# A graph network on one core: POOL prepares and checks the index blocks, and a group's window covers 40 nodes

### What is the reference?

```python
h = maximum(layernorm(x), 0)
agg = segment_sum(edge_attr, dst, 6250) / maximum(counts, 1)      # 64 wide
x = x + relu(concat([agg, h]) @ W1 + b1) @ W2 + b2                # 320 -> 512 -> 256
h = maximum(layernorm(x), 0)
neigh = segment_sum(h[src], dst, 6250) / maximum(counts, 1)       # 256 wide
x = x + h @ w_self.T + b_self + neigh @ w_neigh.T
```

### What was edited?

WIN is 40 instead of 48. The masks (`late`), the float copies and the subtractions of the six index blocks are made by POOL right after it has issued their fetches; the masks go to `below` and `spare` instead of to three other tiles, and the one fused operation of VectorE becomes two of POOL. The check whether the keys lie in their windows is computed by POOL once VectorE has copied them; instead of a reduction over its 432 columns and two additions, TensorE sums all columns over the partitions in two products, and VectorE's last row sum runs over 438 values instead of 5. The transposes of the index blocks (`near_transposes`) stand ahead of the last outer products instead of behind them.

```diff
@@ -55,7 +55,7 @@
     REST = N - TF * P
     TN = TF + 1
     U = T // 2
-    WIN = 48
+    WIN = 40
     NW = -(-N // WIN)
     SLOTS = 6
     PARTS = 3
@@ -218,7 +218,8 @@
         ln0 = sb("ln0", [P, 6, T], F32)
         viol = sb("viol", [P, 11], F32)
         limit = sb("limit", [P, 2], F32)
-        noplace = sb("noplace", [P, NK + 1], F32)
+        noplace = sb("noplace", [P, NK + TWICE], F32)
+        more_places = noplace[:, NK:NK + TWICE]
         wstart = sb("wstart", [P, 1], F32)
         relw = sb("relw", [P, CH], F32)
         tot = sb("tot", [T, 1], F32)
@@ -345,6 +346,7 @@
         s_h1 = sem("s_h1")
         s_near = sem("s_near")
         s_nearin = sem("s_nearin")
+        s_nearkey = sem("s_nearkey")
         s_neartr = sem("s_neartr")
         s_nearsrc = sem("s_nearsrc")
         s_rows = sems("s_rows_", RING)
@@ -620,6 +622,32 @@
                     pool.indirect_dma_start(gidx[0:GR, k, b, :], None, v.rearrange("(e a) -> e a", a=1),
                                             bass.IndirectOffsetOnAxis(ap=gstart[:, b:b + 1], axis=0)).then_inc(s_near, 16)
 
+
+            late = [below[0:GR, k, :] for k in range(2)] + [spare[0:GR, b * SL:(b + 1) * SL] for b in range(GB - 2)]
+            for b in range(GB):
+                pool.tensor_scalar(late[b], iota16[0:GR, :], gshift[:, b:b + 1], -NOKEY * 8, ALU.is_lt, ALU.mult)
+            pool.wait_ge(s_near, 16 * 2 * GB)
+            pool.drain()
+            pool.tensor_copy(gidxf[0:GR, 1, :, :], gidx[0:GR, 1, :, :])
+            for b in range(GB):
+                pool.tensor_scalar(gidxf[0:GR, 0, b, :], gidx[0:GR, 0, b, :], gnode0[:, b:b + 1], None, ALU.subtract)
+            pool.drain()
+            for b in range(GB):
+                ins = pool.tensor_tensor(gidxf[0:GR, 0, b, :], gidxf[0:GR, 0, b, :], late[b], ALU.add)
+            ins.then_inc(s_nearin, 1)
+
+
+            out_of = spare[:, 0:GB * GR]
+            pool.wait_ge(s_nearkey, 1)
+            pool.tensor_scalar(out_of, nearkey, 1.0 - GW, None, ALU.add)
+            pool.drain()
+            pool.tensor_tensor(out_of, out_of, nearkey, ALU.mult)
+            pool.drain()
+            pool.tensor_scalar(out_of, out_of, 0.5, NOKEY, ALU.is_gt, ALU.mult)
+            pool.tensor_scalar(more_places, cntN[:, DT:DT + TWICE], NOKEY, None, ALU.mult)
+            pool.drain()
+            pool.nop().then_inc(s_nopl, 1)
+
             with pool.If(in_places(pool)):
                 pool.wait_ge(n_table, 16 * U)
                 pool.wait_ge(s_nearsrc, 1)
@@ -1124,7 +1152,9 @@
 
                     pe.wait_ge(s_x1[0], U // 2 + 1)
                     pe.wait_ge(s_nopl, 1)
-                    pe.matmul(bank[6][0:1, 0:NK + 1], ones[:, 0:1], noplace[:, :], start=True, stop=True).then_inc(s_noplp, 1)
+                    pe.matmul(bank[6][0:1, 0:NK + TWICE], ones[:, 0:1], noplace[:, :], start=True, stop=True)
+                    pe.matmul(bank[6][0:1, NK + TWICE:NK + TWICE + GB * GR], ones[:, 0:1], spare[:, 0:GB * GR], start=True,
+                              stop=True).then_inc(s_noplp, 1)
 
                 def couples(t, s):
 
@@ -1182,8 +1212,8 @@
                 for s in range(ST):
                     couples(0, s)
                     if s == 1:
+                        near_transposes()
                         all_outer(U // 2, 0)
-                        near_transposes()
                     if s == 5:
                         count_noplace()
                 with pe.If(in_places(pe)):
@@ -1579,39 +1609,11 @@
                                                 twice(n, k).unsqueeze(2).broadcast_to([P, SC, size // 2, 2]), ALU.is_equal)
                     ins.then_inc(s_one, 1)
 
-                def near_in():
-
-                    dve.wait_ge(s_near, 16 * 2 * GB)
-                    late = [spare[0:GR, b * SL:(b + 1) * SL] for b in range(GB - 2)] + [unreached[0:GR, 0:SL], layer1[0:GR, 0:SL]]
-                    dve.drain()
-                    for b in range(GB):
-                        dve.tensor_scalar(late[b], iota16[0:GR, :], gshift[:, b:b + 1], -NOKEY * 8, ALU.is_lt, ALU.mult)
-                    dve.tensor_copy(gidxf[0:GR, 1, :, :], gidx[0:GR, 1, :, :])
-                    dve.drain()
-                    for b in range(GB):
-                        ins = dve.scalar_tensor_tensor(gidxf[0:GR, 0, b, :], gidx[0:GR, 0, b, :], gnode0[:, b:b + 1],
-                                                       late[b], ALU.subtract, ALU.add)
-                    ins.then_inc(s_nearin, 1)
-
                 def near_out():
 
                     dve.wait_ge(s_neartr, 1)
-                    dve.tensor_copy(nearkey, bank[7][:, 0:GB * GR])
+                    dve.tensor_copy(nearkey, bank[7][:, 0:GB * GR]).then_inc(s_nearkey, 1)
                     dve.tensor_scalar(nearsrc, bank[5][:, 0:GB * GR], 0.0, None, ALU.max).then_inc(s_nearsrc, 1)
-                    dve.drain()
-                    out_of = spare[:, 0:GB * GR]
-                    dve.scalar_tensor_tensor(out_of, nearkey, 1.0 - GW, nearkey, ALU.add, ALU.mult)
-                    dve.drain()
-                    dve.tensor_scalar(out_of, out_of, 0.5, NOKEY, ALU.is_gt, ALU.mult)
-                    dve.drain()
-                    dve.tensor_reduce(noplace[:, NK:NK + 1], out_of, AX.X, ALU.add)
-                    dve.drain()
-
-                    for t in range(DT, DT + TWICE):
-                        dve.scalar_tensor_tensor(noplace[:, NK:NK + 1], cntN[:, t:t + 1], NOKEY, noplace[:, NK:NK + 1], ALU.mult,
-                                                 ALU.add)
-                        dve.drain()
-                    dve.nop().then_inc(s_nopl, 1)
 
                 last = U // 2
                 mean_by(last, 0)
@@ -1623,7 +1625,6 @@
                 ln1(last - 1, 0)
                 ln1(last - 1, 1)
                 one_hots(0, 1)
-                near_in()
                 one_hots(0, 2)
                 low_part(last - 1, 0)
                 one_hots(0, 3)
@@ -1638,7 +1639,7 @@
                 dve.wait_ge(s_loT, NK)
 
                 dve.wait_ge(s_noplp, 1)
-                dve.tensor_reduce(viol[0:1, 1:2], bank[6][0:1, 0:NK + 1], AX.X, ALU.add)
+                dve.tensor_reduce(viol[0:1, 1:2], bank[6][0:1, 0:NK + TWICE + GB * GR], AX.X, ALU.add)
                 dve.drain()
 
                 dve.tensor_scalar(flag[0:1, 1:2], viol[0:1, 1:2], NOKEY * (P * (DB * SL + GB * GR) - E), 1.0, ALU.not_equal,
```

### Where does the old version spend its time?

How to read it: one execution, slowest core, us unless ns; L and a number is a source line. 1 busy time by engine, 2 the same in 40 slices (tenths; PEclk the granted TensorE clock), 3 DMA queues, 4 the chain that set the end, 5 groups by cost and what they waited for, 6 DMA issues and landing times.

```text
span 1155.3 us, 30141 instructions
## 1 busy us (share of the span) xinstructions
PE 1062.2 (92%) x11940; PEld 787.8 (68%) x11940; DVE 786.0 (68%) x1849; ACT 491.0 (42%) x957; POOL 525.8 (46%) x503
## 2 busy tenths in 40 slices
PE   3699899999999986999999999999899999999997
PEld 3677777777887764667666667665666766666665
DVE  6878888888846667667566566665566766766661
ACT  4535565332225445344344344443334444434341
POOL 3111111110015642776666666665567666667510
PEclk9899999999999997999999999998999999999999
DMA  8777665666542211333333333332233333333300
GB/s 253 242 216 215 200 166 173 176 178 177 185 137 85 62 34 52 91 93 92 87 92 89 88 91 94 95 96 73 72 90 92 90 98 89 96 92 93 88 28 20
DMA packets 72631, 132.19 MB, mean 114 GB/s; under 512 B 12414, under 2 KB 32594, under 8 KB 72492
## 3 DMA queue, kind: packets, MB, share of 16 engines
q1 hardware_dynamic: 51820, 75.25, 21.7%
q0 software_dynamic: 20672, 55.00, 17.0%
HBM read 117.25 MB, written 12.95 MB: 113 GB/s over the span
## 4 chain that ended last, share of the span: by engine, by line
PE 79%; DVE 7%; issue 4%; ACT 3%; another core or an unknown queue 3%; DVEq 2%; DMA 1%; SPq 0%; ACTq 0%
PE bank L1146 33%; PE couples L1139 10%; PE bank L1165 8%; PE couples L1287 8%; PE bank L1001 6%; PE bank L1014 4%; PE bank L998 2%; PE bank L1177 2%; PE bank L1157 2%; PE couples L1292 2%; PE couples L955 1%; DVE oreg L1418 1%; DVE oreg L1576 1%; ACT areg L778 1%
## 5 line engine op out<-in xcount | busy, mean ns | idle before, releaser
L1146 PE MATMUL bank<-hreg,areg 128*128 128x512 f16 x1862 | 461.6, 385 | 3.5 <-issue 3.5
L631 POOL DMA_INDIRECT wide<-h_table,aggn x332 | 358.8, 1081 | 223.2 <-PE couples L1139 109.5
L778 ACT ACTIVATE areg<-couples 128x784 bf16<-128x784 f32 x304 | 249.2, 824 | 388.3 <-PE couples L1139 310.9
L1146 PEld LDWEIGHTS bank<-hreg,areg 128*128 128x128 bf16 x1862 | 240.8, 144 | 101.8 <-issue 9.4
L1576 DVE TENSOR_TENSOR hids<-iota,kreg 128x1024 bf16<-128x1024 f16 (+1 forms) x304 | 177.5, 625 | 130.7 <-PE couples L1139 103.7
L1576 DVE TENSOR_TENSOR oreg<-iota,kreg 128x1024 bf16<-128x1024 f16 (+1 forms) x304 | 176.9, 623 | 39.0 <-PE couples L1139 28.9
L1287 PEld LDWEIGHTS couples<-oreg,kreg 128*64 128x64 f32 x3232 | 129.2, 143 | 51.5 <-issue 38.7
L1287 PE MATMUL couples<-oreg,kreg 128*64 128x48 f32 x3232 | 136.4, 228 | 26.5 <-DVE oreg L1418 15.6
L599 POOL TENSOR_TENSOR xr<-xr,b2bc 128x512 f32 x25 | 33.2, 1329 | 208.6 <-ACT h0buf L721 208.6
L1418 DVE TENSOR_TENSOR oreg<-iota,wide 128x384 f32<-128x384 f32 x202 | 124.5, 617 | 4.2 <-issue 1.1
L1139 PEld LDWEIGHTS couples<-oreg 128*128 128x128 bf16 x1216 | 68.5, 98 | 59.0 <-DVE oreg L1576 20.1
(11 more groups left out here) (179 smaller groups left out, 1102.8 us busy)
## 6 DMA issues: line engine op xcount, KB each, us to landing
kreg<-in_edge_attr_dram SPq DMA_DIRECT2D x202, 256.0 KB, 3.0
h_table<-hreg SPq DMA_DIRECT2D x25, 256.0 KB
xr<-in_x_dram SPq DMA_DIRECT2D x6, 1024.0 KB, 6.8
wide<-h_table,aggn POOLq DMA_INDIRECT x332
out_dram<-hbuf SPq DMA_DIRECT2D x38, 128.0 KB
out_dram<-h0buf SPq DMA_DIRECT2D x10, 128.0 KB
wide<-in_L_gnn_W_dram SPq DMA_DIRECT2D x2, 512.0 KB, 8.7
hids<-h_table,aggn POOLq DMA_INDIRECT x64
```

The costliest lines, as they stand in the source:

```text
L631: pool.indirect_dma_start(near_rows(n % RING, w), None, table, bass.IndirectOffsetOnAxis(ap=nearsrc[:, k:k + 1], axis=0)).then_inc(s_rows[ ...
L778: act.activation(step.rearrange("p (a k) -> p a k", a=2), cpl[s % 2][:, :, 0:BC * KEYS], ACT.Copy).then_inc(s_adj, 1)
L1146: ins = pe.matmul(bank[4 + par], adj[:, par, :, h], htab[:, h, :], start=(h == 0), stop=(h == TN - 1))
```

### What were the times without the change?

| what | us |
|---|---|
| median of 3 runs | 1147.36 |
| the runs | 1147.1, 1147.36, 1165.86 |
| the profiled execution, its time | 1157.36 |
| the profiled execution, its span | 1155.3 |
| TensorE busy | 1062.2 (92%) |
| VectorE busy | 786.0 (68%) |
| ScalarE busy | 491.0 (42%) |
| GpSimd (POOL) busy | 525.8 (46%) |
| one-hots of the edge stage (L1418, VectorE), 202 | 124.5, 617 ns each |
| additions of 128x512 f32 by POOL (L599), 25 | 33.2, 1329 ns each |

### What was expected?

TensorE was taken to bound the edge stage, busy 34.84 of 36 us. Savings of 3 to 6 (one-hots), 2 to 4 (products) and 1 to 2 us (handover) were summed to 6 to 12 less: 1138 us, range 1126 to 1149.

### Did it help?

About level: a run takes 0.44% more time than it did.

| | us |
|---|---|
| before, median of 42 runs | 1152.98 |
| changed kernel, median of 42 runs | 1157.52 |
| ratio, with its 95% interval | 1.0044 (1.0026 to 1.0063) |
| profiled execution of the changed kernel, its time / its span | 1159.49 / 1156.4 |

The changed kernel is slower by 0.44%, about 5 us; the forecast was 1138 us. As a ratio it was 0.992, which would be 1143.6 us here. The edge stage did become shorter. The handover between the layers became longer by more.

The account below looks back on a forecast made before the run.

Parts of the forecast that it names:

- The window, in the edge stage: Edge stage, up to about 322 us: width 40 shrinks VectorE's one-hots, 3 to 6 us back; TensorE's products, 2 to 4.
- The 2 to 4 us put down to TensorE's own products: Edge stage: a group's 24 products shrink from 48 to 40 columns, but their time was not expected to follow columns.
- The f32 ones: TensorE's f32 products in the edge stage: they seemed held by their weight loads, so fewer columns would save little.
- The handover: Between the layers: VectorE gives up the check and masks made in otherwise waiting time; the chain shortens by 1 to 2 us.
- The strongest way to the other side: Handover: POOL finishes late, transposes ahead of outer products hold TensorE 5 us, window gives nothing; 1152 us, no separate chance.
- The row that was at hand: POOL's 1.33 us for 512 elements, used to price each of the check's three passes over 432 elements at about 1.1 us.
- The check: Handover: POOL checks in three passes of about 1.1 us each; TensorE gets the counts near 445 instead of at 445.97.

### Why was the prediction wrong?

**The main cause.** The change is two changes. The window of 40 nodes alone made the kernel faster by 0.56% (ratio 0.9944, 0.9909 to 0.9979), the work moved to POOL and the new order of TensorE's queue alone made it slower by 1.06% (1.0106, 1.0067 to 1.0145), which is 12.2 us. Together that is 1.0049, and 1.0044 was measured. The loss lies in the handover between the layers: from VectorE's first one-hot for the count matrix to the first dense product it took 32.86 us before and 45.98 after. TensorE reached the transposes of the index blocks and stood for 8.47 us, because POOL had the blocks ready only 17.1 us after its last fetch, and the last outer products, for which VectorE waited 12.00 us, were queued behind those transposes. With the preparation put back on VectorE, and all else as changed, that stop was 0.56 us and the handover 37.13 us.

VectorE's first one-hot does not lie equally far from the end of the edge stage in all profiles, so here is a second count, from the start of the last one-hot of the edge stage to the first dense product, one profile of each kernel:

| kernel | us | against before |
|---|---|---|
| before | 129.6 | |
| window of 40 alone | 128.0 | -1.6 |
| all of the change but the window | 142.0 | +12.4 |
| changed | 141.3 | +11.8 |
| changed, preparation back on VectorE | 131.4 | +1.8 |
| changed, outer products ahead of the transposes | 135.2 | +5.6 |
| changed, check back on VectorE | 140.3 | +10.7 |
| changed, without POOL's first drain | 141.3 | +11.7 |

The gain of the window lies for the most part ahead of this stretch. By both counts the preparation on POOL is the main cause: back on VectorE it gives back 8.9 us of the handover, 10.0 us by the table. The order of the queue alone gives back 5.1 or 6.1 us, which are a part of the same loss and not a further one. The check is the minor part, with 1.3 or 1.1.

**The window, in the edge stage: the forecast was 5 to 10 us, and 6.4 us was measured.** The interval of the measured gain is 2.4 to 10.5 us. The reason given was half right. That the one-hots shrink and that TensorE waits for them less was right: they went from 0.55 to 0.48 us, and the last of the 202 started at 321.4 and 324.2 us in the two profiles with 48 nodes, at 317.2 to 319.9 in the six with 40. TensorE's waits for the one-hots fell from 13.3 to 9.8 us between 30 and 322 us. The 2 to 4 us put down to TensorE's own products all but did not show: the 24 products of a group take 0.57 us with 48 columns and 0.57 with 40, and the quickest quarter of the groups in the trace at most 575 and 569 ns, which makes 1.2 us over 202 groups. The f32 ones were said to be held by their weight loads, which have the same 64 columns in both kernels. No run changed the weight columns, so this stays an inference. The Trainium skill, "TensorE: Matmul & The Clock Gate", section "LDWEIGHTS (loading the stationary operand)", says that a load's time goes by the columns of the weights; the trace agrees as far as the loads of 64 columns took 138 ns each with 48 moving columns and 141 with 40.

**The handover: the forecast was 1 to 2 us less, and it became 13.1 us more. This is the step that failed.** The sum priced the check's three passes on POOL, and had no term at all for the masks, the copy, the subtractions and the additions there; they were taken as free because VectorE had made them in time it would otherwise have waited. They were free on VectorE: there the six masks, the copy and the six fused subtractions ended 3.5 us after they began, while it waited for TensorE's first count product. On POOL they took 4.2 us for the masks, 5.8 for the copy and subtractions and 2.5 for the additions, and a further 4.4 in which POOL stood. TensorE came to the transposes at 427.2; what reached beyond that, 8.47 us, hid behind nothing.

**The strongest way to the other side was named, and was the right mechanism: POOL late, transposes ahead of the outer products, TensorE held up by 5 us.** It was given too small a size (8.47 us; 11.02 with the window of 48) and no chance of its own, and its time, 1152 us, lies outside the stated range of 1126 to 1149. As a ratio to the 1147.36 that it was counted from it is 1.004, which is what was measured, but by luck: it set 5 us for the loss and nothing for the window, where the POOL part cost 12.2 us and the window gave 6.4.

The row that was at hand, an addition of 128x512 on POOL in 1.33 us, would not have shown the size. Nineteen small computations, 3,072 columns in all, make 8.0 us by it (an estimate by columns). From a last fetch that ended at 421.35 in the kernel before, the blocks would have been ready at 429.4, ahead of VectorE's 431.1. Measured were 12.5 us of computation and 4.4 of standing: a mask of 72x128 takes 0.70 us where its columns make 0.33, and no row that the forecast used shows what a drain behind such fetches costs.

**What the order alone cost.** With the outer products put back ahead of the transposes, and POOL as late as in the change, the handover was 40.93 us: 5.05 us of the 13.1 come from the order. By the second count of the table it is 6.1 of 11.8. Part of the cost is the clock. These are the busy times by engine in stretches of the changed kernel (columns: stretch and length, busy us and instructions of PE, PEld, DVE, ACT and POOL, TensorE's granted clock, DMA share, GB/s):

```profile
427.00:431.00 4.00, 0.21 (x5) 0.06 (x2) 3.42 (x5) 3.93 (x12) 3.93 (x4) 1.00 0.00 0
431.00:435.00 4.00, 0.00 (x0) 0.00 (x0) 0.23 (x1) 1.45 (x3) 3.84 (x9) 0.57 0.20 66
435.00:440.00 5.00, 4.32 (x19) 3.82 (x20) 0.00 (x0) 0.00 (x0) 0.54 (x2) 0.50 0.00 0
440.00:443.00 3.00, 3.00 (x12) 2.38 (x11) 0.00 (x0) 0.00 (x0) 0.00 (x0) 0.70 0.00 0
```

While TensorE stood, its granted clock fell to 0.50, which is 1.2 of its 2.4 GHz, and the transposes and outer products behind the stop took 1.67 and 5.98 us; with the preparation on VectorE, where the stop was 0.56 us, they took 0.94 and 3.67. The difference is 3.0 us.

**The check: it was forecast at 1.1 us for each of three passes and counts at 445 instead of 445.97.** The passes took 1.33, 1.56 and 1.79 us, and between the copy of the keys and TensorE's sum lay 6.46 us instead of 5.54; the two sums of f32 columns and the longer row sum behind them cost another 0.35. VectorE gained its 2.3 us, but the dense products waited for the flag, which hangs on the sum of the checks, and not for VectorE's one-hots. A move of work from VectorE to POOL did not shorten the path, it lengthened it by 1.3 us. The check alone put back on VectorE took the handover only to 43.50 us, 1.3 of these 2.5 us by the check itself, so it is the minor part.

**What stays open.** The second layer has the same instructions in both kernels, and took 704.3 us in the profile of before and 696.5 in that of after; over eight profiles of these kernels it lies between 694 and 706. Such a difference between two single profiles hides the 13 us of the handover in their spans (1155.3 and 1156.4); only the many runs and the stretch itself show it. Whether a late start is in part made up in the second layer was not tested; the POOL part alone cost 12.2 us of time for 13.3 us of handover, so it would be little. Why POOL's drain takes 4.3 us was not settled, only where it falls.

### What carries over to other kernels?

Work that an engine does while it waits is free there and need not be free elsewhere: price every moved instruction on its new engine, from the moment at which its input lands to the moment at which the consumer's queue reaches it. Do not put a consumer of late data ahead of work that is ready in an in-order queue; the data's lateness is then everybody's. When a change bundles two effects, time each alone; here a gain of 6.4 us was hidden behind a loss of twice its size. And before a stretch is used as the measure of an experiment, see that the row it is counted from has not moved: without POOL's first drain the handover was 3.8 us shorter, and nothing was gained.

### What did the runs show of the hardware that was not expected?

- **A drain of POOL behind indirect fetches costs 4.4 us, once.** POOL stood that long at the first drain after its fetches in each of six profiles: 4.41 us behind the masks in the changed kernel, with the window of 48, with the outer products first, and with the check on VectorE; 4.43 behind the subtractions where the first drain was left out; 4.43 inside the check, which began 16.9 us after the last fetch and ahead of which POOL had nothing to do. The later drains of the same profiles let the next instruction start 0.14 to 0.17 us after the one ahead. POOL's wait for the fetched data was over at 420.1 us in the changed kernel, where the drain began, and the cast began at 427.07. The drain at the end of the program, with no computation between it and the last fetch of rows, ended 8.9 us after that fetch was issued, in all eight profiles. Waiting for the data did not make the drain cheaper, and leaving one drain out moved the cost to the next; no run was without one.
- **POOL against VectorE on small tiles.** Six masks of 72x128 took 4.2 us on POOL and 1.27 on VectorE, a factor of 3.3. A product of 128x432 took 1.00 us on POOL while VectorE was idle, 1.56 beside VectorE's one-hots, and VectorE's fused addition and product 0.61, which is 1.6 without the neighbour and 2.6 with it. The Trainium skill, "GPSIMD Engine Reference", section "3. Performance versus the Vector engine", gives a factor of 1.96 for a two-input addition on a tile of 2048 columns; the two-input product of this case lies on either side of it, and the masks, with one input, lie well above.
- **VectorE and POOL slow each other down.** VectorE's pair of one-hots takes 1.16 us by itself, and also while POOL stands; it takes 1.96 us at 450.27 beside POOL's product and 1.79 at 426.89 beside its cast. POOL's product takes 1.56 us instead of 1.00 and its cast 1.19 instead of 0.82. Beside the first pass of the check, which has one input, the pair takes only 1.24. The Trainium skill, "SBUF — State Buffer", section "SBUF: two separate sides", says that the two engines share one pair of ports under a lock when VectorE has two inputs in SBUF, as a one-hot does, and POOL reads SBUF; the trace agrees that both lose time, and shows it as longer instructions and not as waits.
- **f32 products with 64 weight columns hardly get cheaper from 48 to 40 moving columns**: with the eight bf16 ones of a group, at most 575 ns for the quickest quarter of the groups with 48 and 569 with 40.
